# VectorE's rotation ahead of the normalising in a slot of attention

### What is the reference?

```python
x = seq * rsqrt(mean(seq * seq, -1) + eps) * g_norm
q, k, v = split_heads(x @ W_qkv)                  # 16 heads of 64
q = q * cos + rotate_half(q) * sin
k = k * cos + rotate_half(k) * sin
q, k, v = map(seg_fold, (q, k, v))                # segments of 64 tokens
k = concatenate((pm_k, k)); v = concatenate((pm_v, v))   # 16 kept keys and values
scores = where(mask, q @ k.T * 64 ** -0.5, -1e30)
attn = softmax(scores)                            # 64 x 80 per head and segment
out = (attn @ v) @ W_out
```

### What was edited?

In each slot of VectorE's attention loop the rotation is issued behind the maximum and ahead of the reciprocal and the normalising; until now it was issued behind them.

```diff
                 if s < ALL:
                     find_max(s)
+                if (s + 1) // 2 + LEAD < PROJ * GROUPS:
+                    rotate((s + 1) // 2 + LEAD, s % 2)
                 if 0 <= s - 1 < ALL:
                     invert_sums(s - 1)
                     normalise(s - 1)
-                if (s + 1) // 2 + LEAD < PROJ * GROUPS:
-                    rotate((s + 1) // 2 + LEAD, s % 2)
```

### What does the profiler show before the change?

How to read it: one execution, slowest core, us unless ns; L and a number is a source line. 1 busy time by engine, 2 the same in 40 slices (tenths; PEclk the granted TensorE clock), 3 DMA queues, 4 the chain that set the end, 5 groups by cost and what they waited for, 6 DMA issues and landing times. The chain is left out here.

```text
span 678.0 us, 14365 instructions
## 1 busy us (share of the span) xinstructions
PE 539.9 (80%) x4330; PEld 418.8 (62%) x4330; DVE 409.2 (60%) x1268; ACT 354.4 (52%) x1126; POOL 340.8 (50%) x390
## 2 busy tenths in 40 slices
PE   2433699999866888999899998999887579999970
PEld 1323477888754565776667675767656447778860
DVE  4877445554455587677877687768737534444535
ACT  3231366766532365666466654666574245666640
POOL 4443567777414444454535453545403745777740
PEclk9999899999989797999989998999999778999995
DMA  8410212412123775777666776777600011111115
GB/s 266 120 48 18 60 40 83 122 51 53 45 79 63 146 158 96 138 146 134 133 115 133 139 144 116 130 145 138 118 22 15 1 31 32 52 52 54 53 36 186
DMA packets 76232, 62.93 MB, mean 93 GB/s; under 512 B 42176, under 2 KB 60992, under 8 KB 76160
## 3 DMA queue, kind: packets, MB, share of 16 engines
q0 software_dynamic: 15232, 27.02, 20.8%
q1 hardware_dynamic: 58816, 33.96, 20.1%
q10 hardware_dynamic: 2112, 1.05, 0.5%
HBM read 20.18 MB, written 8.26 MB: 42 GB/s over the span
## 5 line engine op out<-in xcount | busy, mean ns | idle before, releaser
L1000 ACT ACTIVATE scratch<-bank,neg_max 128x80 f32<-128x80 f32 x256 | 81.3, 323 | 86.0 <-DVE neg_max L1385 85.8
L930 ACT ACTIVATE hidden<-bank 128x512 f32<-128x512 f32 x110 | 65.7, 597 | 83.6 <-PE bank L634 41.6
L1619 POOL DMA_INDIRECT y_rows<-values,to_row x78 | 76.8, 984 | 55.1 <-DVE values L1338 37.8
L1612 POOL DMA_INDIRECT values<-x_rows,from_row x78 | 77.4, 992 | 36.1 <-issue 21.4
L1378 DVE TENSOR_TENSOR hidden<-bank,tables 128x512 f32<-128x512 f32 x96 | 65.8, 687 | 40.5 <-PE bank L492 19.7
L1643 POOL DMA_DIRECT2D hidden<-hidden x64 | 56.6, 1025 | 50.0 <-DVE hidden L1378 48.9
L1330 DVE TENSOR_TENSOR h_lo<-bank,h_hi 128x512 fp32r<-128x512 f32 x78 | 53.9, 691 | 45.5 <-ACT h_hi L966 45.5
L655 PE MATMUL bank<-w,h_hi 128*128 x312 | 79.1, 331 | 0.9 <-DVE values L1338 0.9
L657 PE MATMUL bank<-w,h_lo 128*128 x312 | 69.4, 222 | 0.0
L1643 POOL DMA_DIRECT2D scratch<-hidden x44 | 38.1, 1013 | 59.6 <-DVE scratch L1378 59.5
L743 PE MATMUL bank<-probs_t,values 80*64 80x64 f32 x1024 | 53.9, 227 | 14.1 <-ACT acc L1013 14.0
(11 more groups left out here) (157 smaller groups left out, 1324.1 us busy)
## 6 DMA issues: line engine op xcount, KB each, us to landing
hidden<-hidden POOLq DMA_DIRECT2D x64, 128.0 KB, 3.6
k_mem<-hidden SPq DMA_DIRECT2D x64, 128.0 KB, 3.4
values<-v_staged SPq DMA_DIRECT2D x128, 64.0 KB, 3.5
scratch<-hidden POOLq DMA_DIRECT2D x44, 128.0 KB, 3.8
values<-weights SPq DMA_DIRECT2D x18, 256.0 KB, 3.5
onehot_mem<-y_rows SPq DMA_DIRECT2D x20, 128.0 KB, 2.5
q_rot<-hidden POOLq DMA_DIRECT2D x20, 128.0 KB, 4.0
values<-pm_v SPq DMA_DIRECT2D x16, 128.0 KB, 4.8
```

The lines of the kernel that those rows point to most:

```text
L930: nc.scalar.activation(hidden[:, u % SR, :], bank[at][:], ACT.Silu).then_inc(hid_silu, 1)
L1000: nc.scalar.activation(probs[s % PR][:, h * KEYS:(h + 1) * KEYS], bank[2 + s % 2][:, h * KEYS:(h + 1) * KEYS], ACT.Exp, bias=neg_max[:, s ...
L1612: nc.gpsimd.indirect_dma_start(out=x_block[n % GR], out_offset=None, in_=x_rows[f], in_offset=bass.IndirectOffsetOnAxis(ap=from_row[:, b:b ...
L1619: nc.gpsimd.indirect_dma_start(out=y_rows[f], in_=y_block[n % YR], in_offset=None, out_offset=bass.IndirectOffsetOnAxis(ap=to_row[:, b:b + ...
```

### What were the times without the change?

| | before |
|---|---|
| time, median of 3 runs | 678.85 us (675.62 to 678.96) |
| the profiled execution's own time | 680.15 us |
| its span | 678.0 us |
| PE busy | 539.9 us (80%) |
| DVE busy | 409.2 us (60%) |
| ACT busy | 354.4 us (52%) |
| POOL busy | 340.8 us (50%) |
| mean granted TensorE clock | 0.945 |

### What happened to the run time?

The kernel now needs 1.3% more time.

| | before | after |
|---|---|---|
| median | 678.09 us (4 runs: 675.62, 677.33, 678.85, 678.96) | 686.75 us (4 runs: 685.35, 685.80, 687.69, 688.67) |
| ratio | | 1.013, 95% interval 1.0092 to 1.0168 |
| span of the profiled execution | 678.0 us | 683.7 us |
| first to last maximum of attention | 221.7 to 500.6: 278.9 us | 222.5 to 504.3: 281.8 us |
| the rest of the span | 399.1 us | 401.9 us |

The change made the kernel 1.3% slower, by 8.7 us in the medians. Of the 5.7 us, 2.9 us lie between the first and the last maximum of attention.

A forecast was written before the change was run, and what follows sets the result against it. TensorE was taken to set attention's pace, so only its waits for VectorE, directly or through ScalarE, count. Overruns +4.5, weightings +3.1, projections -3.6 gave +4 us, or 682.5 us, within 673 to 692 us; chance 0.44 of slower by over 0.5%.

The forecast's parts named there:

- TensorE sets the pace: Between attention's slots: TensorE works in order, VectorE follows; the change counts only where TensorE waits for VectorE, directly or through ScalarE.
- The margin of 0.70 us in the slot shown: Profiled odd slot: normalised unit ready near 386.85 us instead of 385.33, loaded by the transposition at 387.55, leaving 0.70 us.
- some 4.5 us: Transpositions: one in five of the 64 odd slots overruns its margin by about 0.35 us, some +4.5 us.
- the next maximum slips and the weightings behind ScalarE's copies pay for it: Maximum, exponential and copy slip up to 0.48 us; 13 weightings waiting for a copy lose at most 6.2 us, half counted.
- the earlier rotation gives back half of 7.2 us to the projections: 15 projections waited for a rotation; up to 15 x 0.48 = 7.2 us returns, half counted since VectorE is busy there.
- The 10.1 us: Projections' waits for a rotation before the change: 15 of them, 4.1 + 3.1 + 2.9 = 10.1 us.
- the odd slots lose by the transpositions and the weightings alone: Attention: the only losses summed were +4.5 us for overrun odd slots and +3.1 us for weightings behind ScalarE's copies.
- one in five: Estimated share of the 64 odd slots, with little other TensorE work or a longer-waiting rotation, that overrun the margin.

### Why was the prediction right?

The main cause of the loss is the odd slots' rotation: it waits for a projection that TensorE makes only after the slot's scores, and with the change this wait stands ahead of the normalising and the next maximum, work that was ready. With the rotation ahead of the normalising in odd slots only, the kernel took 691.0 us against 677.0 us (+14.0 us). With only this wait moved forward and the order of the operations left as it was, it took 686.8 against 679.7 us (+7.1 us; 5 to 11 us by the interval). With the projection made a slot earlier, so that nothing is waited for, the same move in odd slots took the time from 704.4 to 701.7 us, no loss; with the earlier projection the kernel is slower as a whole and VectorE idles for over 90 us ahead of its maxima, so this agrees with the cause without excluding others. The even slots, whose rotation waits for nothing new and frees the projection's bank, pull the other way: changed alone they took 670.4 us against 677.0 us (-6.6 us). By the medians the two halves sum to +7.4 us, and the change measured +8.7 us; between the first and the last maximum of the profiled executions they sum to +0.6 us, and the change has +2.9 us, so the halves do not simply add up there.

Where TensorE's matmuls idled in the profiled executions (us; the first two rows between the first and the last maximum, the others by the view of waits from 220 to 520 us):

| | before | the change | odd slots alone | even slots alone | the wait alone |
|---|---|---|---|---|---|
| first to last maximum | 278.9 | 281.8 | 287.6 | 270.8 | 284.5 |
| TensorE idle in it | 26.4 | 28.1 | 35.4 | 19.8 | 34.6 |
| weighting, for ScalarE's copy | 14.0 | 18.3 | 15.6 | 14.8 | 15.3 |
| transposition, for a normalising | 0 | 2.5 | 5.0 | 0 | 0 |
| projection, for a rotation | 7.6 | 2.5 | 9.7 | 1.6 | 13.8 |
| output projection, for ScalarE | 2.7 | 3.5 | 3.5 | 2.4 | 3.6 |

**That TensorE sets the pace, and that only its waits for VectorE, directly or through ScalarE, count** held in the main. Its idle time moved with the length of attention in each kernel: +1.7 us of +2.9, +9.0 of +8.7, -6.7 of -8.1, +8.2 of +5.6. The rest is its busy time, which differed by up to 2.6 us at granted clocks of 0.96 to 0.98.

**The margin of 0.70 us in the slot shown**, from the normalised unit to its transposition in the new order, held. In the same slot after, the normalising started at 388.90 us, took 0.33 us, and the transposition loaded it at 389.98 us, which leaves 0.75 us. That it would be overrun elsewhere, at a cost of some 4.5 us, was of the right kind and too high: 8 loads waited 5.3 us for a normalising, of which 2.5 us reached TensorE's matmuls.

**That the next maximum slips and the weightings behind ScalarE's copies pay for it**, at most 6.2 us and 3.1 us as counted, held: the maxima of these two slots stood 2.14 us apart, not 1.80 us, and the weightings' waits grew by 4.3 us.

**That the earlier rotation gives back half of 7.2 us to the projections** was too small: their matmuls' waits fell by 5.1 us with the change and by 6.0 us with the even slots alone, so little came back as a debt. The 10.1 us from which it was worked out were the waits of the weight loads; the matmuls themselves waited 7.6 us. A second effect had not been counted: GpSimd's adding DMAs start behind that rotation, and with the even slots alone VectorE's waits for them fell from 18.7 to 5.7 us. That this added to the gain is not shown.

**That the odd slots lose by the transpositions and the weightings alone** was incomplete. Changed alone, they added 5.0 and 1.6 us there, but also 2.1 us at the projections, whose bank VectorE, a wait behind, frees late, and 0.8 us at the output projection. The medians' +14.0 us (8.7 to 19.8 us by the interval) is more than these waits add up to, and where the remainder lies is open.

So in the trace of the change itself the losses, 2.5 + 4.3 + 0.8 = 7.6 us, are as large as the 4.5 + 3.1 = 7.6 us of the prediction, though divided otherwise, and the gain is 5.1 us instead of 3.6 us. That leaves +2.5 us where +4 us was forecast (which on 678.85 us makes 682.85 us, not the 682.5 us written). The medians grew by 8.7 us, twice the forecast, and the profiled pair does not show all of it: the execution profiled before lay 2.1 us above its kernel's median, the one after 1.0 us below, so the waits of this pair understate the loss, and where the rest of it lies is open. The direction rested on the mechanism, and in part on luck: the shares "one in five" and "half" were guesses, and with the whole 7.2 us given back the same sum would have been +0.4 us.

That VectorE passes its wait on to what is issued behind it can be read in the trace after. The sums that the reciprocal at 388.71 us needs were read out at 384.76 us, and it still started only when the maximum and the rotation ahead of it were through.

```profile
384.76 0.20 ACT L1000 ACTIVATION_READ_ACCUMULATOR scratch<-bank,neg_max 128x1 f32 x1
```

The Trainium skill, page "PSUM — Partial Sum Buffer", section "Engine vs sequencer instructions", states that the queues of ScalarE, VectorE and GpSimd are strictly first in, first out. The trace agrees: the reciprocal's input was ready at 384.76 + 0.20 us, and it started 3.75 us later, in its place in the queue.

### What carries over to other kernels?

Before an operation is moved forward in an in-order queue, look at what ended the idle time ahead of it: an operation that finds its input ready and frees something can go early, one that waits for an engine that is still working holds up all that is ready behind it (here 0.48 us of ready work per slot). Where a loop alternates between the two kinds, move them apart: here the even half alone was worth 1.2%, the odd half cost 2.1%, and together they looked like a small loss. Look, beside the wait that an earlier step shortens, at the DMAs that start behind it; here the waits for them fell by 13.0 us, though what that was worth is not shown. And compare a profiled execution with the median of its kernel before a difference is read from a pair: here the pair showed 5.7 of the medians' 8.7 us.

### What did the runs show of the hardware?

The part of the span outside attention's maxima, where all these kernels issue the same instructions but for the start and the end of the slots, took either 398 to 399 us or 402 us. It was 399.1, 398.2, 398.4, 398.1 and 398.6 us in the profiled executions whose mean granted clock of TensorE was 0.945, 0.955, 0.951, 0.948 and 0.949 (before, odd slots turned, even slots turned, the wait alone, and odd slots turned with the earlier projection), and 401.9 and 401.6 us in those with 0.943 and 0.936 (the change, and the earlier projection alone). These means mix stretches at the full level, 2.4 GHz, and at the lower one, 1.2 GHz: before, the rows have 1.00 from 600 to 640 us, with TensorE busy for 38.3 of 40 us, and 0.50 from 660 to 678 us, where it did nothing.

Of the 2.8 us that the change's profiled execution lost outside attention's maxima, 2.0 us lie behind the last of them (177.4 to 179.4 us). There, 15 to 30 us behind that maximum, the same 57 matmuls were busy for 9.25 us at a granted clock of 0.94 before, and for 13.54 us at 0.66 after:

```profile
515.60:530.60 15.00, 9.25 (x57) 7.05 (x56) 11.92 (x38) 4.94 (x9) 8.94 (x11) 0.94 0.06 17
519.30:534.30 15.00, 13.54 (x57) 10.76 (x56) 9.01 (x35) 4.94 (x9) 5.92 (x9) 0.66 0.06 17
```

With the odd slots turned alone they took 9.23 us at 0.98. So the 2.0 us go with the granted clock, and the 2.8 us are not shown to be the change's own.
